# Layer-norm stage: where the row sum, the transposes and the 32-bit normalisation are done

### What is the reference?

```python
# layer 1: a diagonal linear recurrence, gelu, layer norm, residual, layer norm
bu = u @ Bmat.T;  x[t] = -softplus(A) * x[t-1] + bu[t]
y = x @ Cmat.T + u @ Dmat.T
x1 = layernorm(u + clamp(layernorm(gelu(y)) * gamma + beta))
# layer 2: dense feed-forward and product-key experts, residual, layer norm
sim = (x1 @ W_q.T) . keys            # two halves, top 8 of 64 each
scores = top8(pair sums of the two top-8 lists)
gate = silu((x1 . down_embed[expert]) * softmax(scores))
ffn = silu(x1 @ W_up.T) @ W_down.T + sum(gate * up_embed[expert])
out = layernorm(x1 + ffn)
```

### What does the change do?

The sum over a row, from which the second layer norm takes the mean, is accumulated by VectorE's residual addition; ScalarE keeps the sum of squares alone. The scales of the sums are moved into GpSimd's small operations, and the two factors of each tile are kept in `rn`. The bf16 tile is transposed by SyncE's DMA queue, from `x1b` into `stage`, and no longer by TensorE, PSUM and ScalarE; the identity matrix goes. In that queue the transposes of the last tiles stand ahead of the last stores and loads of the stage. TensorE takes the scores of a tile one iteration earlier. The 32-bit normalisation (`act_x1`) moves into the first four cycles of the feed-forward stage, and VectorE's addition waits for its own tile.

The diff, without the allocations and the renumbered waits:

```diff
...
@@ -205,14 +204,18 @@
                 load_x1T(sp, 0)
             if i >= 5:
                 store_xy(sp, i - 5)
+            if i >= 2:
+                transpose_x1(sp, i - 2)
             if i == 14:
 
                 sp.wait_ge(s_y, 8)
                 load_xy(sp, 0)
                 load_xy(sp, 1)
                 load_xy(sp, 2)
+        store_x1t(sp, NT - 3)
+        transpose_x1(sp, NT - 2)
         store_xy(sp, NT - 5)
-        store_x1t(sp, NT - 3)
+        transpose_x1(sp, NT - 1)
 
         sp.wait_ge(s_y, NT)
         load_x1T(sp, 1)
...
@@ -239,8 +242,16 @@
             store_out(sp, i, s_out_sp)
         sp.wait_ge(s_out_sp, 16 * 6)
 
+    def transpose_x1(sp, i):
+        sp.wait_ge(s_x1b, i + 1)
+
+        if i >= 2:
+            sp.wait_ge(s_x1st[i % 2], 16 * (i // 2))
+            sp.wait_ge(s_sims, i - 1)
+        sp.dma_start_transpose(stage[i % 2].rearrange("p (k c) -> p k c", k=KC), x1b[i % 2]).then_inc(s_xtr[i % 2], 16)
+
     def store_x1t(sp, i):
-        sp.wait_ge(s_trev, i + 1)
+        sp.wait_ge(s_xtr[i % 2], 16 * (i // 2 + 1))
         sp.dma_start(x1t_h[i], stage[i % 2]).then_inc(s_x1st[i % 2], 16)
 
     def transpose_gates(sp, q):
...
@@ -364,14 +374,15 @@
     def pool_second(g, i):
         b = 4 * i
         s = st[i % 2]
-        g.wait_ge(s_ls, 2 * (i + 1))
+        root = rn[:, 2 * i:2 * i + 1]
+        g.wait_ge(s_ls, i + 1)
         g.tensor_scalar(s[:, 13:14], s[:, 10:11], s[:, 10:11], s[:, 11:12], ALU.mult, ALU.subtract).then_inc(s_second, 1)
         g.wait_ge(s_second, b + 1)
-        g.tensor_scalar(s[:, 13:14], s[:, 13:14], -1.0, EPS, ALU.mult, ALU.add).then_inc(s_second, 1)
+        g.tensor_scalar(s[:, 13:14], s[:, 13:14], -1.0 / (D * D), EPS, ALU.mult, ALU.add).then_inc(s_second, 1)
         g.wait_ge(s_second, b + 2)
-        g.tensor_tensor(s[:, 6:7], s[:, 13:14], mhalf[:], ALU.pow).then_inc(s_second, 1)
+        g.tensor_tensor(root, s[:, 13:14], mhalf[:], ALU.pow).then_inc(s_second, 1)
         g.wait_ge(s_second, b + 3)
-        g.tensor_scalar(s[:, 7:8], s[:, 10:11], s[:, 6:7], -1.0, ALU.mult, ALU.mult).then_inc(s_second, 1)
+        g.tensor_scalar(rn[:, 2 * i + 1:2 * i + 2], s[:, 10:11], root, -1.0 / D, ALU.mult, ALU.mult).then_inc(s_second, 1)
 
 
     def pool_small2(g, i):
...
@@ -450,18 +461,8 @@
                              keys_s[:, jb * 64:(jb + 1) * 64], start=True, stop=True)
             m.then_inc(s_fold, 1)
 
-    def pe_tr(t, i):
-        t.wait_ge(s_x1b, i + 1)
-        if i == 0:
-            t.wait_ge(s_id, 16)
-        else:
-            t.wait_ge(s_trev, i)
-        for k in range(KC):
-            m = t.transpose(ptr[:, k * 128:(k + 1) * 128], x1b[i % 2][:, k * 128:(k + 1) * 128], id_b[:])
-        m.then_inc(s_tr, 1)
-
     def pe_sims(t, i):
-        t.wait_ge(s_trev, i + 1)
+        t.wait_ge(s_xtr[i % 2], 16 * (i // 2 + 1))
         if i == 0:
             t.wait_ge(s_wk, KC)
         elif i == NT - 2:
...
@@ -499,8 +500,6 @@
             t.wait_ge(s_h, idx - 2)
         elif idx < 2:
             t.wait_ge(s_gelu, 2 * (NT - 1) + i + 1)
-        else:
-            t.wait_ge(s_trev, NT)
         rhs = x1T[n % 2].rearrange("p (t k c) -> p k t c", t=4, k=KC)
         for kc in range(KC):
             m = t.matmul(up_bank(idx)[:], half(wu, i // 4)[:, kc * 512 + (i % 4) * 128: kc * 512 + (i % 4 + 1) * 128], rhs[:, kc],
...
@@ -546,25 +545,19 @@
             if blocks:
                 pe_own_bu(t, i // 4 + 1, blocks[0])
             pe_y_half(t, i, 1)
-            if i >= 3:
-                pe_tr(t, i - 3)
             if blocks:
                 pe_own_bu(t, i // 4 + 1, blocks[1])
             if i == 0:
                 pe_fold(t)
-            if i >= 4:
-                pe_sims(t, i - 4)
+            if i >= 3:
+                pe_sims(t, i - 3)
 
         pe_g(t, 0, 0)
-        pe_tr(t, NT - 3)
-        pe_sims(t, NT - 4)
+        pe_sims(t, NT - 3)
         pe_g(t, 0, 1)
-        pe_tr(t, NT - 2)
-        pe_sims(t, NT - 3)
         pe_g(t, 0, 2)
+        pe_sims(t, NT - 2)
         pe_g(t, 0, 3)
-        pe_tr(t, NT - 1)
-        pe_sims(t, NT - 2)
         pe_up(t, 0, 0)
         pe_sims(t, NT - 1)
         for i in range(1, 8):
...
@@ -597,7 +590,7 @@
                           accum_out=st[i % 2][:, h:h + 1]).then_inc(s_gelu, 1)
         sc.wait_ge(s_gelu, 2 * i + 2)
         if i >= 2:
-            sc.wait_ge(s_ls, 2 * (i - 1))
+            sc.wait_ge(s_ls, i - 1)
         sc.activation(junk, acc[i], AF.Square, scale=1.0 / 32.0,
                       accum_out=st[i % 2][:, 2:3]).then_inc(s_sq, 1)
 
...
@@ -605,26 +598,21 @@
         sc.wait_ge(s_second, 4 * (i + 1))
 
         if i >= 2:
-            sc.wait_ge(s_tr, i - 1)
-        sc.activation(x1b[i % 2], acc[i], AF.Identity, bias=st[i % 2][:, 7:8], scale=st[i % 2][:, 6:7]).then_inc(s_x1b, 1)
-        sc.activation(acc[i], acc[i], AF.Identity, bias=st[i % 2][:, 7:8], scale=st[i % 2][:, 6:7]).then_inc(s_x1, 1)
+            sc.wait_ge(s_xtr[i % 2], 16 * (i // 2))
+        sc.activation(x1b[i % 2], acc[i], AF.Identity, bias=rn[:, 2 * i + 1:2 * i + 2],
+                      scale=rn[:, 2 * i:2 * i + 1]).then_inc(s_x1b, 1)
+
+
+    def act_x1(sc, i):
+        sc.activation(acc[i], acc[i], AF.Identity, bias=rn[:, 2 * i + 1:2 * i + 2],
+                      scale=rn[:, 2 * i:2 * i + 1]).then_inc(s_x1, 1)
 
 
     def act_stat(sc, i):
         sc.wait_ge(s_ln, 4 * (i + 1))
 
         sc.wait_ge(s_sq, min(i + 2, NT))
-        sc.activation(junk, acc[i], AF.Identity, scale=1.0 / D, accum_out=st[i % 2][:, 10:11]).then_inc(s_ls, 1)
-        sc.wait_ge(s_ls, 2 * i + 1)
-        sc.activation(junk, acc[i], AF.Square, scale=1.0 / 32.0, accum_out=st[i % 2][:, 11:12]).then_inc(s_ls, 1)
-
-    def act_trev(sc, i):
-        sc.wait_ge(s_tr, i + 1)
-
-        if i >= 2:
-            sc.wait_ge(s_x1st[i % 2], 16 * (i // 2))
-            sc.wait_ge(s_sims, i - 1)
-        sc.activation(stage[i % 2], ptr[:], AF.Copy).then_inc(s_trev, 1)
+        sc.activation(junk, acc[i], AF.Square, scale=32.0, accum_out=st[i % 2][:, 11:12]).then_inc(s_ls, 1)
 
     def act_exp(sc, i):
         sc.wait_ge(s_c1, 6 * (i + 1))
...
@@ -686,25 +674,20 @@
                     sc.wait_ge(s_fold, kc + 1)
                     sc.activation(wk[:, kc * 512:(kc + 1) * 512], (ps[6] if kc % 2 == 0 else ps[5])[:],
                                   AF.Copy).then_inc(s_wk, 1)
-            if i >= 3:
-                act_trev(sc, i - 3)
             if i >= 2:
                 act_norm(sc, i - 2)
             if i >= 1:
                 act_stat(sc, i - 1)
+        act_gev(sc, 0, 0)
         act_exp(sc, NT - 5)
         act_norm(sc, NT - 2)
-        act_gev(sc, 0, 0)
-        act_trev(sc, NT - 3)
+        act_gev(sc, 0, 1)
         act_stat(sc, NT - 1)
         act_exp(sc, NT - 4)
-        act_gev(sc, 0, 1)
-        act_trev(sc, NT - 2)
+        act_gev(sc, 0, 2)
         act_norm(sc, NT - 1)
         act_exp(sc, NT - 3)
-        act_gev(sc, 0, 2)
         act_gev(sc, 0, 3)
-        act_trev(sc, NT - 1)
 
         sc.wait_ge(s_sims, NT)
         act_h(sc, 0, 0)
...
@@ -716,16 +699,22 @@
         act_exp(sc, NT - 1)
         act_h(sc, 0, 6)
         act_h(sc, 0, 7)
+        act_x1(sc, 0)
         act_gev(sc, 1, 0)
         act_gev(sc, 1, 1)
         act_silu(sc, 1)
+        act_x1(sc, 1)
         act_gev(sc, 1, 2)
         act_silu(sc, 2)
+        act_x1(sc, 2)
         act_gev(sc, 1, 3)
         act_silu(sc, 3)
+        act_x1(sc, 3)
         act_silu(sc, 4)
         for i in range(8):
             act_h(sc, 1, i)
+            if i % 2 == 1:
+                act_x1(sc, 4 + i // 2)
         act_silu(sc, 5)
         act_gev(sc, 2, 0)
         act_gev(sc, 2, 1)
...
@@ -738,6 +727,8 @@
             act_h(sc, 2, i)
             if i == 2:
                 act_silu(sc, 9)
+            if i % 2 == 1:
+                act_x1(sc, 8 + i // 2)
         for n in range(3, NCY):
             act_cycle(sc, n)
         act_fin(sc, NT - 6)
...
@@ -776,6 +767,8 @@
             act_stat2(sc, n - 1, 3)
         for i in range(8):
             act_h(sc, n, i)
+            if i % 2 == 1 and n == 3:
+                act_x1(sc, 12 + i // 2)
             if i == 3 and n == 3:
                 act_silu(sc, q + 2)
             if i == 5:
...
@@ -821,7 +814,7 @@
         v.tensor_scalar(z, z, -CLAMP, CLAMP, ALU.max, ALU.min).then_inc(s_ln, 1)
         v.wait_ge(s_ln, b + 3)
         v.wait_ge(s_utk, 16 * (i + 1))
-        v.tensor_tensor(z, z, utk, ALU.add).then_inc(s_ln, 1)
+        v.scalar_tensor_tensor(z, z, 1.0, utk, ALU.mult, ALU.add, accum_out=s[:, 10:11]).then_inc(s_ln, 1)
 
 
 
...
@@ -936,7 +929,7 @@
         a = acc[4 * (n % NCH) + tt][:, h * 512:(h + 1) * 512]
         v.wait_ge(s_outp, idx + 1)
         if n < NCH:
-            v.wait_ge(s_x1, NT)
+            v.wait_ge(s_x1, 4 * n + tt + 1)
         else:
             v.wait_ge(s_acc, (n - NCH + 1) * 8)
         v.tensor_tensor(a, a, ps[4 + idx % 3][:], ALU.add).then_inc(s_acc, 1)
...
```

(14 more changed lines are left out.)

### What did one profiled run look like?

How to read it: one execution, slowest core, us unless ns; L and a number is a source line. 1 busy time by engine, 2 the same in 40 slices (tenths; PEclk the granted TensorE clock), 3 DMA queues, 4 the chain that set the end, 5 groups by cost and what they waited for, 6 DMA issues and landing times.

```text
span 1259.6 us, 16410 instructions; the slowest of 8 cores (1252.8 to 1259.6 us)
## 1 busy us (share of the span) xinstructions
PE 1170.3 (93%) x5440; PEld 525.5 (42%) x5440; DVE 1012.1 (80%) x1223; ACT 609.5 (48%) x664; POOL 175.1 (14%) x255
## 2 busy tenths in 40 slices
PE   5999999986798999799899999999999999999986
PEld 1444444432343444344444444444444444343433
DVE  1773688978889899978798798979889798879753
ACT  0003699999643443434342624444353435656561
POOL 4000444433000000000000000000000001515240
PEclk9898999997999999899999999999999999999999
DMA  9993433264922227369621347832125884223131
GB/s 136 171 194 73 100 102 118 85 138 152 163 59 76 67 51 134 59 133 80 148 78 31 84 93 142 157 86 76 34 76 100 130 153 103 68 79 93 38 109 67
DMA packets 104050, 127.07 MB, mean 101 GB/s; under 512 B 71584, under 2 KB 72736, under 8 KB 98592
## 3 DMA queue, kind: packets, MB, share of 16 engines
q0 software_dynamic: 10080, 54.69, 25.3%
q1 hardware_dynamic: 93888, 71.33, 23.8%
HBM read 141.90 MB, written 16.78 MB: 126 GB/s over the span
## 4 chain that ended last, share of the span: by engine, by line
PE 71%; ACT 8%; issue 7%; DVE 7%; DMA 5%; POOL 1%; ACTq 0%; DVEq 0%; POOLq 0%; SPq 0%
PE ps L490 15%; PE ps L506 14%; PE ps L529 13%; PE ps L525 13%; PE ps L410 8%; PE ps L428 3%; PE ps L435 3%; DMA arena<-uem 3%; DVE arena L915 2%; PE ps L474 1%; DMA arena<-u_pre 1%; DMA arena<-arena 1%; ACT arena L651 1%; ACT arena L655 1%; DVE arena L907 1%
## 5 line engine op out<-in xcount | busy, mean ns | idle before, releaser
L651 ACT ACTIVATE arena<-arena 128x4096 bf16<-128x4096 bf16 x64 | 231.3, 3614 | 279.5 <-DVE arena L915 279.3
L490 PE MATMUL ps<-arena 128*128 128x512 bf16 x1024 | 232.7, 386 | 17.9 <-ACT arena L647 17.9
L525 PE MATMUL ps<-arena 128*128 128x512 bf16 x1024 | 243.4, 381 | 6.3 <-DMA arena<-uem 3.2
L529 PE MATMUL ps<-arena 128*128 128x512 bf16 x1024 | 243.4, 381 | 5.1 <-DMA arena<-arena 5.1
L506 PE MATMUL ps<-arena 128*128 128x512 bf16 x1024 | 228.3, 383 | 17.4 <-ACT arena L655 17.4
L490 PEld LDWEIGHTS ps<-arena 128*128 128x128 bf16 x1024 | 100.6, 99 | 147.4 <-issue 34.2
L890 DVE TENSOR_TENSOR arena<-arena 128x1024 bf16<-128x1024 uint16 x256 | 159.5, 685 | 2.9 <-DMA arena<-xy_h 2.9
L506 PEld LDWEIGHTS ps<-arena 128*128 128x128 bf16 x1024 | 100.4, 99 | 142.2 <-issue 24.9
L942 DVE TENSOR_TENSOR arena<-arena,ps 128x512 f32<-128x512 f32 x128 | 87.6, 684 | 86.0 <-PE ps L529 85.7
L525 PEld LDWEIGHTS ps<-arena 128*128 128x128 bf16 x1024 | 100.4, 98 | 128.7 <-issue 9.2
L529 PEld LDWEIGHTS ps<-arena 128*128 128x128 bf16 x1024 | 100.4, 98 | 127.5 <-issue 8.1
(11 more groups left out here) (95 smaller groups left out, 860.9 us busy)
## 6 DMA issues: line engine op xcount, KB each, us to landing
arena<-x1t_h SPq DMA_DIRECT2D x16, 1024.0 KB, 7.7
arena<-xy_h SPq DMA_DIRECT2D x64, 256.0 KB, 2.9
arena<-det POOLq DMA_DIRECT2D x8, 1024.0 KB, 15.0
arena<-u_tok SPq DMA_DIRECT2D x16, 512.0 KB, 4.2
arena<-wupt POOLq DMA_DIRECT2D x8, 1024.0 KB, 17.6
arena<-wdnt POOLq DMA_DIRECT2D x8, 1024.0 KB, 11.2
arena<-uem POOLq DMA_DIRECT2D x8, 1024.0 KB, 17.2
out<-arena POOLq DMA_DIRECT2D x10, 512.0 KB, 3.0
```

The source lines that it names most:

```text
L490: m = t.matmul(ps[h][:], x1T[n % 2][:, tt * D + kc * 128: tt * D + (kc + 1) * 128], half(wg, h)[:, kc * 512:(kc + 1) * 512], start=(kc == ...
L525: t.matmul(bank[:], hs[:, ic * CH + tt * 128: ic * CH + (tt + 1) * 128], half(wd, h)[:, ic * 512:(ic + 1) * 512], start=(ic == 0), stop=False)
L529: m = t.matmul(bank[:], sT[(4 * n + tt) % 6][:, ec * 128:(ec + 1) * 128], half(we, h)[:, ec * 512:(ec + 1) * 512], start=False, stop=(ec = ...
L651: sc.activation(mw[q % 2], mw[q % 2], AF.Silu, scale=1.0 / XS).then_inc(s_silu, 1)
```

### How long did it take before?

| | before |
|---|---|
| time, median of 3 runs (lowest to highest) | 1270.58 us (1270.54 to 1277.49) |
| the profiled execution's own time; its span | 1261.13 us; 1259.6 us |
| busy share of the span: PE, DVE, ACT, POOL | 93%, 80%, 48%, 14% |
| granted TensorE clock, mean of the eight cores' range | 0.974 to 0.980 |
| stretch 200 to 225 us: busy PE, DVE, ACT, POOL | 25.00, 22.40, 23.94, 10.53 us |
| stretch 275 to 300 us: busy PE, DVE, ACT, POOL | 15.26, 18.41, 24.11, 7.44 us |
| DMA share, stretches 275 to 300 and 325 to 350 us | 0.65, 0.84 |

### Faster or slower?

The kernel now needs 1.4% more time.

The changed kernel is slower: 1287.7 us (median of 6 runs) against 1270.56 us for the kernel before on the same chip, a ratio of 1.0145 with a 95% interval of 1.0112 to 1.0179. The profiled execution has a span of 1284.2 us, 24.6 us longer than before. The feed-forward stage from its first output matmuls on has kept its length (387.92 to 1259.6 us before, 413.89 to 1284.2 us after, within 2 us of each other), so all of the loss lies ahead of it. Medians here are over all runs; the ratios leave out the executions that were disturbed, and where the two differ the ratio counts.

A forecast was written before the change was run, and what follows sets the result against it. The prediction took TensorE to bound the kernel until about 240 us, then ScalarE to about 305 us, with VectorE binding there after the change. 11 + 4 - 1 = 14 us won gave 1257 us, between 1247 and 1269.

The forecast's parts named there:

- TensorE binds until about 240 us: Until about 240 us TensorE is busy throughout; losing nine transposes of 0.45 us from the chain wins 4 us.
- ScalarE loses 3.3 us per tile, VectorE then binds at about 10 us: From 240 to about 305 us ScalarE's 12.3 us per tile loses 3.3; VectorE binding at about 10 leaves 2.2 won.
- Over five tiles 11 us: Between about 240 and 305 us, 2.2 us won per tile gives 11 us over five tiles.
- 1 us given back by the moved normalisations: 16 normalisations of 1.23 us move to a later, half-idle ScalarE; the first stand before evictions for TensorE, costing 1 us.
- The transposes take 3.1 us to land, so nothing is counted for them: DMA transposes land in 3.1 us, less than the time between a tile's normalisation and score matmul, so cost nothing.
- The strongest case against: At 325 to 350 us the last two transposes meet weight loads, land some 8 us late each: 1273 us; slower 0.09.
- Sum: 14 us: Total gain ahead of about 305 us: 11 from ScalarE's stretch plus 4 from TensorE's, less 1 given back.

### Why was the prediction wrong?

The main cause: the transposes by DMA share the 16 DMA engines with the weight loads of the next stage. On the slowest core the transpose of the last tile lands 29.3 us after its issue (27.5 to 29.3 us on the eight cores), where the median of all 16 takes 3.3 us, and TensorE stands still for 27.6 us. With the transposes by DMA put in alone the kernel takes 1.0176 of the time before; with the whole change, but the down-projection and expert weights (4 MB) issued only after the last transpose has landed, it takes 0.9999, where the whole change takes 1.0145.

Point by point:

- *TensorE binds until about 240 us, and its transposes cost 0.45 us a tile, over nine tiles 4 us.* The rate is right: on core 2 the score matmuls followed each other at 12.53 us before and 12.09 us after. The sum is not: the first tile's transpose, with the DMA engines busy throughout (DMA share 1.03), took 9.6 us and stands in the chain, and from the first tile's gelu to the twelfth's only 1.5 us were won (137.7 us before, 136.2 after, means of the eight cores).
- *ScalarE loses 3.3 us per tile, VectorE then binds at about 10 us.* Right: the steps became 9.85 us, and the sum costs VectorE an accumulator read of 82 ns. *Over five tiles 11 us.* Slightly mis-sized: ScalarE's steps were 12.3 us for four tiles. With the sum and the late normalisation alone, and no up-projection loads (wu) in the way, these four steps took 39.8 us instead of 49.2, so 9.4 us were won.
- *1 us given back by the moved normalisations.* Of those 9.4 us 6.5 were left at the gate transpose just ahead of the first output matmuls. Most of the difference was gone by the last selection (7.6 us left there), which stands ahead of all the moved normalisations in ScalarE's program; to them goes at most the 1.1 us behind it, up to that point.
- *The transposes take 3.1 us to land, so nothing is counted for them.* This is the step that failed. The 3.1 us were the median of 64 gate transposes, all of them in the feed-forward stage, whose stretches from 350 to 475 us have DMA shares of 0.12 to 0.34. What sets the end is the few that meet 1 MB loads, and those take about as long as the loads: 17.2 us beside the up-projection weights (wu, 2 MB), 29.3 us beside the down-projection and expert weights (wd and we, 4 MB), each in a chain where TensorE works in order and waits. The page before showed it, by a DMA share of 0.84 in the very stretch and by loads of 1 MB that took 11 to 18 us to land:

```profile
...
arena<-wupt POOLq DMA_DIRECT2D x8, 1024.0 KB, 17.6
arena<-wdnt POOLq DMA_DIRECT2D x8, 1024.0 KB, 11.2
arena<-uem POOLq DMA_DIRECT2D x8, 1024.0 KB, 17.2
...
```

- *The strongest case against: the last two transposes land 8 us late each, 1273 us, with 0.09 for slower.* The right mechanism with the wrong size: the last one landed 26 us late (29.3 less 3.3) and an earlier one, tile 11's, 14 us late (17.2 less 3.3). Both lie in the chain of core 2. It deserved the larger chance, since nothing in the change kept the transposes and the weight loads apart: GpSimd issues wd and we right behind its own last small operation for tile 15, from 320.8 us on, and that operation also releases the tile's normalisation, so that its transpose follows 1.4 us later.
- *Not foreseen at all: the gain's own collision.* With TensorE's transposes kept, the sum and the late normalisation alone moved the time by nothing that is clear of the noise (0.9994, 0.9958 to 1.0029). VectorE, now faster, waits 1.4 to 5.1 us for a load of the input tile that lands 9.6 to 13.4 us after its issue, beside the 2 MB of wu; before the change no core's chain has a DMA there. Leaving those loads out brought 0.39% (0.11 to 0.68%), while it brought the kernel before nothing (1.0020, 0.9988 to 1.0052). The intervals with and without the loads overlap, so how much of the gain this wait took is not shown by the times.
- *Sum: 14 us.* With wd and we held back and wu not loaded the whole change took 0.9913 (0.9884 to 0.9942) of the time before, a gain of 11 us. So with these two collisions out of the way the sum was not far off; the term put at nothing made a loss of 18 us (by the ratio) out of the gain.

How the engines share explains the size. The 16 transposes raised the span's packets under 512 bytes from 71,584 to 88,336, or 1,047 for each transpose, some 65 for each of 16 engines. In the wait for the last one GpSimd's queue (q0, the weights) and SyncE's queue (q1, the transpose) moved packets nearly one for one, though the weights' are 7.3 KB each and the transpose's about 250 bytes; the first two lines are of 328 to 349 us, the last two of 349 to 352 us (core 2; queue: packets, MB, share of 16 engines):

```profile
...
q0 software_dynamic: 464, 3.40, 97.3%
q1 hardware_dynamic: 473, 0.12, 5.5%
...
q1 hardware_dynamic: 780, 0.57, 104.2%
q0 software_dynamic: 19, 0.03, 5.5%
...
```

About half of the small packets went beside the large ones, and the rest went in the last 3 us, when the large ones had run out. So the transpose ended at 351.4 us, with the last weights at 351.0. The Trainium skill, page "DMA: Bandwidth & Descriptors", section "Queues, rings and completion order", says that an engine takes turns between its queues one packet at a time. The trace agrees in its counts, 464 and 473. In the wait for tile 11's transpose the counts are alike as well (187 and 190 packets, 272 to 281 us; SyncE's queue then carried a load of 512 KB besides).

What stays open: in the profiled execution of the whole change the gate transpose just ahead of the first output matmuls starts 22.7 us late (18.7 us, counted from the stage's first gelu), and the split of that between the 29.3 us, the 17.2 us and what VectorE's faster steps won was not run one by one. Holding back wd and we takes 23 us off it (21 us, counted so), but moves their own collision onto the gates' transposes and the stores (11.3 and 20.8 us in two chains), so that the number for the last transpose by itself is about that or more. Why the stage began 4 us later in that execution is open too.

### What carries over to other kernels?

A median time to landing is the price of a transfer in the stretch where most of them ran. Before moving work from an engine to the DMA queues, look up what else the 16 engines carry at the moments that set the end, and price the transfer by the loads that it meets there; with large loads issued by another queue, order them by a semaphore behind the small transfer that is waited for. And when an engine is relieved, look at the single-buffered loads that its pace had hidden: one of them can be the next wait.

### What did the runs show of the hardware?

- A small transfer is not ahead of large ones of another queue: 256 KB transposed landed in 3.0 us in quiet stretches, and in 27.5 to 29.3 us on all eight cores beside 4 MB of weights, issued within 1.4 us of it on the slowest. With those held back, and 1 MB of its own queue behind it, it took 3.1 us.
- A transpose that is held up holds up its issuing queue as well: while the last transpose and a 1 MB load behind it were on their way, SyncE's next store took 22.6 us just to be issued (19.0 to 22.6 us on the eight cores), where others take 0.32 us (timeline of SyncE's queue, 120 to 420 us):

```profile
...
325.20 22.60 SPq L271 DMA_DIRECT2D xy_h<-arena  x1
...
351.49 0.32 SPq L255 DMA_DIRECT2D x1t_h<-arena  x1
...
```

  Busy engines alone do not do this: with wd and we held back, and the transpose landed before them, a store was issued in 0.32 us in a stretch (320 to 330 us, core 2) with a DMA share of 1.04:

```profile
...
321.74 0.32 SPq L271 DMA_DIRECT2D xy_h<-arena  x1
...
```

- The waits cost TensorE something beyond themselves. In the wait of 14.9 us for tile 11's transpose the granted clock fell (0.62 from 272 to 287 us, mean), and the eight score matmuls behind it ran at 0.50, the lower of the two levels, and took 3.57 us, where they take 1.89 us in a busy stretch at 1.00. From 325 to 350 us, with no matmul at all, it was 0.53.
